# Softmax denominators of a fused attention and mixture-of-experts layer: key tiles added on GpSimd before one 512-column pass on TensorE

### Which function is being tuned?

```python
xn = _layernorm(x)
q, k, v = (proj(Wq), proj(Wk), proj(Wv))        # 16 heads of 32
q = q * cos + rotate_half(q) * sin
k = k * cos + rotate_half(k) * sin
scores = jnp.einsum('bhqd,bhkd->bhqk', q, k) / math.sqrt(HD)
scores = jnp.where(causal, -jnp.inf, scores)
attn = jax.nn.softmax(scores, axis=-1)
out = jnp.einsum('bhqk,bhkd->bhqd', attn, v)
out = jnp.einsum('bsh,oh->bso', out.transpose(0, 2, 1, 3).reshape(B, S, H), Wo)
...
g = jax.nn.silu(jnp.einsum('ech,ehi->eci', x_ec, w_gate))
u = jnp.einsum('ech,ehi->eci', x_ec, w_up)
y = jnp.einsum('eci,eih->ech', g * u, w_down)
...
x = x + attention(xn) + experts(xn)
```

### What was edited?

GpSimd adds the key tiles of the masked exponentials of a group into a new tile `acc` (one copy of 128 columns and adds of 384, 128 and 256 columns, each for 4 heads), right behind the masks of each unit. The row sums are then 4 matmuls of 512 columns over `acc` instead of 16 over `prob`. The values of a group are formed where its sums were, and the sums where the values were. The exponentials of the next group also wait for the adds. Leading waits on the masks go from the sums to the values.

```diff
@@ -620,6 +620,7 @@
         by_sin = sb("by_sin", [P, 2, S])
         v = sb("v", [P, NT, H])
         prob = sb("prob", [P, GH, PW])
+        acc = sb("acc", [P, GH, S])
         wo_out = prob[:, :, 0:H]
         wgu = sb("wgu", [P, 2, 2, KC, I])
         wdn = sb("wdn", [P, 2, IC, H])
@@ -654,7 +655,7 @@
         rope_read, sin_done, swap_done, qk_ready, v_ready = count("rope_read"), count("sin_done"), count("swap_done"), count("qk_ready"), count("v_ready")
         s_read, shift_hi, shift_lo, shift_in = count("s_read"), count("shift_hi"), count("shift_lo"), count("shift_in")
         exp_done, masked, pv_done = count("exp_done"), count("masked"), count("pv_done")
-        sum_done = count("sum_done")
+        sum_done, acc_done = count("sum_done"), count("acc_done")
         o_inv, o_ready, o_hi, o_lo = count("o_inv"), count("o_ready"), count("o_hi"), count("o_lo")
         wo_ready = count("wo_ready")
         gu_in, dn_in = count("gu_in"), count("dn_in")
@@ -841,6 +842,27 @@
                         nc.gpsimd.affine_select(out=view, in_=view, compare_op=ALU.is_ge, fill=0.0, base=0,
                                                 pattern=[[0, GH], [1, P]], channel_multiplier=-1).then_inc(masked, 1)
 
+                def key_sums(g, u):
+
+                    n = NG * i + g
+                    if u == 0:
+                        pool.wait_ge(sum_done, START + n)
+                        pool.wait_ge(masked, START + NT * n + 1)
+                        take_wait()
+                        nc.gpsimd.tensor_copy(acc[:, :, 0:P], prob[:, :, KOFF[0]:KOFF[0] + P]).then_inc(acc_done, 1)
+                    elif u == 1:
+                        pool.wait_ge(masked, START + NT * n + 3)
+                        nc.gpsimd.tensor_tensor(acc[:, :, P:S], prob[:, :, KOFF[0] + P:KOFF[0] + S],
+                                                prob[:, :, KOFF[1]:KOFF[1] + S - P], ALU.add).then_inc(acc_done, 1)
+                        pool.wait_ge(acc_done, START + NT * n + 2)
+                        nc.gpsimd.tensor_tensor(acc[:, :, 3 * P:S], acc[:, :, 3 * P:S],
+                                                prob[:, :, KOFF[3]:KOFF[3] + P], ALU.add).then_inc(acc_done, 1)
+                    else:
+                        pool.wait_ge(masked, START + NT * n + 4)
+                        pool.wait_ge(acc_done, START + NT * n + 3)
+                        nc.gpsimd.tensor_tensor(acc[:, :, 2 * P:S], acc[:, :, 2 * P:S],
+                                                prob[:, :, KOFF[2]:KOFF[2] + 2 * P], ALU.add).then_inc(acc_done, 1)
+
                 if is_first(i):
                     pool.wait_ge(table_ready, 1)
                     gather(0, 0)
@@ -853,10 +875,12 @@
                     if g:
                         scatter(g)
                     causal(g, 0)
+                    key_sums(g, 0)
                     if g and g < NG - 1:
                         add_expert(g, 1)
                     for u in range(1, UN):
                         causal(g, u)
+                        key_sums(g, u)
                 add_expert(NG - 1, 1)
                 pool.wait_ge(wo_ready, START + NT * (i + 2))
                 pool.wait_ge(added, FIRST + 16 * (ADDS * i + 2 * PAIRS))
@@ -887,6 +911,7 @@
                 def exps(g, u):
                     if u == 0:
                         act.wait_ge(pv_done, START + NG * i + g)
+                        act.wait_ge(acc_done, START + NT * (NG * i + g))
                         if g == 0:
                             act.wait_ge(added, FIRST + 16 * ADDS * i)
                     first = T_UNITS[u][0][0]
@@ -1133,13 +1158,18 @@
 
                 def values(g):
 
-                    heads(g, o_bank, lambda t, h: v[:, t, (GH * g + h) * HD:(GH * g + h + 1) * HD]).then_inc(pv_done, 1)
-
-                def sums(g):
-
                     pe.wait_ge(masked, START + NT * (NG * i + g + 1))
                     pe.wait_ge(o_ready, START + NG * i + g)
-                    heads(g, sum_bank, lambda t, h: ones[:]).then_inc(sum_done, 1)
+                    heads(g, o_bank, lambda t, h: v[:, t, (GH * g + h) * HD:(GH * g + h + 1) * HD]).then_inc(pv_done, 1)
+
+                def sums(g):
+
+                    pe.wait_ge(acc_done, START + NT * (NG * i + g + 1))
+                    pe.wait_ge(o_ready, START + NG * i + g)
+                    for h in range(GH):
+                        last = nc.tensor.matmul(sum_bank[h * HD:(h + 1) * HD, :], ones[:], acc[:, h], start=True,
+                                                stop=True, skip_group_check=True)
+                    last.then_inc(sum_done, 1)
 
                 def expert_down(g):
                     pe.wait_ge(heT_ready, START + PAIRS * i + g + 1)
@@ -1186,12 +1216,12 @@
                     scores(g, 0)
                     if g:
                         expert_turn(i, g)
-                        sums(g - 1)
+                        values(g - 1)
                     else:
                         project_values(1)
                     scores(g, 1)
                     if g:
-                        values(g - 1)
+                        sums(g - 1)
                     else:
                         project_values(2)
                     scores(g, 2)
@@ -1219,8 +1249,8 @@
                 if more:
                     expert_turn(i, PAIRS)
                 output(1, range(NG - 1))
+                values(NG - 1)
                 sums(NG - 1)
-                values(NG - 1)
                 output(2, range(NG - 1))
                 output(3, range(NG - 1))
                 pe.wait_ge(o_lo, START + NG * (i + 1))
```

More of the change, by code:

```diff
@@ L644, in stage_two @@
         pool_zero = sb("pool_zero", [P, 2])
-        pool_idle = sb("pool_idle2", [P, 48])
+        pool_idle = sb("pool_idle2", [P, 64])
         idle = sb("idle2", [P, 13 * NG])
@@ L1134, in values @@
                 def values(g):
+                    pe.wait_ge(masked, START + NT * (NG * i + g + 1))
+                    pe.wait_ge(o_ready, START + NG * i + g)
                     heads(g, o_bank, lambda t, h: v[:, t, (GH * g + h) * HD:(GH * g + h + 1) * HD]).then_inc(pv_done, 1)
                 def sums(g):
-                    pe.wait_ge(masked, START + NT * (NG * i + g + 1))
+                    pe.wait_ge(acc_done, START + NT * (NG * i + g + 1))
                     pe.wait_ge(o_ready, START + NG * i + g)
-                    heads(g, sum_bank, lambda t, h: ones[:]).then_inc(sum_done, 1)
+                    for h in range(GH):
+                        last = nc.tensor.matmul(sum_bank[h * HD:(h + 1) * HD, :], ones[:], acc[:, h], start=True,
+                                                stop=True, skip_group_check=True)
+                    last.then_inc(sum_done, 1)
                 def expert_down(g):
```

### What does the profiler show before the change?

How to read it: one execution, slowest core, us unless ns; L and a number is a source line. 1 busy time by engine, 2 the same in 40 slices (tenths; PEclk the granted TensorE clock), 3 DMA queues, 4 the chain that set the end, 5 groups by cost and what they waited for, 6 DMA issues and landing times.

```text
span 1508.6 us, 25778 instructions
## 1 busy us (share of the span) xinstructions
PE 1382.6 (92%) x9192; PEld 863.6 (57%) x9192; DVE 859.8 (57%) x2626; ACT 372.8 (25%) x745; POOL 418.7 (28%) x712
## 2 busy tenths in 40 slices
PE   5999989878999999999999999999999999999996
PEld 4777777664446644754474457545654574466444
DVE  6777677753464565556464656455645474637461
ACT  2222121101332124123312321242133303230321
POOL 0455454441331124023302320242023202221321
PEclk9999999979999999999999999999999999999997
DMA  6232323163764265526553546363637264661532
GB/s 209 97 112 84 112 84 126 43 205 125 223 221 116 84 224 192 177 66 217 161 183 98 192 144 183 98 210 127 185 126 235 75 184 144 227 172 46 192 92 32
DMA packets 140090, 219.66 MB, mean 146 GB/s; under 512 B 18640, under 2 KB 85968, under 8 KB 139936
## 3 DMA queue, kind: packets, MB, share of 16 engines
q1 hardware_dynamic: 123824, 192.28, 36.6%
q0 software_dynamic: 16144, 25.74, 9.4%
HBM read 184.30 MB, written 33.98 MB: 145 GB/s over the span
## 4 chain that ended last, share of the span: by engine, by line
PE 53%; issue 14%; DVE 7%; ACT 4%; DMA 1%; DVEq 0%; POOL 0%; ACTq 0%; SPq 0%
PE ring L56 15%; PE ring L1164 6%; PE ring L1105 6%; PE ea L1059 6%; PE eb L1149 6%; PE eb L1059 5%; DVE peak L985 3%; PE ring L1111 2%; ACT prob L896 2%; PE ring L1090 1%; ACT shift_t L921 1%; PE sum_bank L1129 1%; DVE ring L985 1%; PE o_bank L1129 1%; PE ring L1173 1%
## 5 line engine op out<-in xcount | busy, mean ns | idle before, releaser
L794 POOL TENSOR_TENSOR pool_idle<-pool_zero 128x1 f32<-128x1 f32 x264 | 70.7, 268 | 876.9 <-PE ea L1048 344.8
L985 DVE CUSTOM_DVE_ANT_0 ring<-ring,mask 128x384 f32<-128x384 f32 (+3 forms) x512 | 233.5, 522 | 73.9 <-issue 73.8
L896 ACT ACTIVATE prob<-ring 128x512 f32<-128x512 f32 (+1 forms) x384 | 170.9, 532 | 127.9 <-PE ring L1111 127.9
L1090 PE MATMUL ring<-qk 32*128 32x128 f32 (+3 forms) x1024 | 153.2, 469 | 15.1 <-ACT prob L896 13.0
L949 DVE SCALAR_TENSOR_TENSOR he<-he,ea 128x384 f32<-128x384 f32 x32 | 17.7, 554 | 241.6 <-ACT he L879 241.6
L76 POOL DMA_INDIRECT slots<-entry,row_u x128 | 134.6, 1052 | 37.3 <-issue 37.2
L992 DVE RECIPROCAL by_cos<-sum_bank 128x512 f32<-128x512 f32 x32 | 107.2, 3350 | 48.9 <-PE sum_bank L1129 48.9
L1090 PEld LDWEIGHTS ring<-qk 32*128 32x128 f32 x1024 | 80.6, 184 | 67.9 <-issue 34.1
L1105 PE MATMUL ring<-qk 32*128 32x512 f32 (+3 forms) x1024 | 104.9, 471 | 12.0 <-ACT shift_t L921 10.7
L1059 PE MATMUL ea<-wgu,xeT 128*64 128x384 f32 x512 | 107.7, 499 | 2.7 <-DMA wgu<-in_w_up 2.0
L1059 PE MATMUL eb<-wgu,xeT 128*64 128x384 f32 x512 | 104.5, 486 | 0.0
(11 more groups left out here) (163 smaller groups left out, 2523.0 us busy)
## 6 DMA issues: line engine op xcount, KB each, us to landing
wgu<-in_w_gate SPq DMA_DIRECT2D x64, 768.0 KB, 8.1
wgu<-in_w_up SPq DMA_DIRECT2D x64, 768.0 KB, 9.8
wdn<-in_w_down SPq DMA_DIRECT2D x64, 768.0 KB
x_in<-in_x SPq DMA_DIRECT2D x8, 1024.0 KB, 6.0
xn_rows<-xn SPq DMA_DIRECT2D x8, 1024.0 KB, 4.3
out_rows<-y_out SPq DMA_DIRECT2D x32, 256.0 KB, 2.0
x_rows<-xn_rows SPq DMA_DIRECT2D x8, 1024.0 KB, 8.7
out_rows<-prob POOLq DMA_DIRECT2D x8, 1024.0 KB, 12.7
```

The costliest lines, as they stand in the source:

```text
L896: nc.scalar.activation(prob[:, h, KOFF[first]:KOFF[first] + width], bank_of("t", g, u, h)[:, 0:width], ACT.Exp, scale=SCALE)\
L985: last = nc.vector.tensor_tensor_reduce(out=part, in0=part, in1=mask[:, S - width:S], scale=1.0, scalar=-3e38, op0=ALU.add, op1=ALU.max, a ...
L1090: last = nc.tensor.matmul(b[:, col:col + width], qk[rows, 0, g, t * P:(t + 1) * P], qk[rows, 1, g, 0:width], start=(n == 0), stop=True, sk ...
```

### How long did it take before?

| what | value |
|---|---|
| median of 3 runs | 1514.5 us |
| the profiled execution: time / span | 1510.58 us / 1508.6 us |
| TensorE busy | 1382.6 us, 92% of the span |
| VectorE busy | 859.8 us, 57% |
| ScalarE busy | 372.8 us, 25% |
| GpSimd busy | 418.7 us, 28% |
| matmuls of the row sums, 1024 instructions | 79.5 us busy |
| granted TensorE clock, mean | 0.972 |

### What was predicted before the run?

The prediction took TensorE, busy for 92% of the span, to bound the kernel. From 1514.5 us it added 74 us for late values and took off 7 us at sequence ends, about 1581 us; it predicted 1580 us, range 1540 to 1608 us.

### Faster or slower?

Slower: a run takes 9.1% more time than it did.

The changed kernel takes 1653.8 us (median of 4 runs, 1651.3 to 1654.3) where the kernel before, beside it, takes 1515.6 us: a ratio of 1.091 with a 95% interval of 1.089 to 1.093. It is 138 us slower. The profiled execution has a span of 1649.5 us, 140.9 us more than before.

The account below looks back on a forecast made before the run.

Parts of the forecast that it names:

- The direction: Whole kernel: the changed kernel is slower than the one before, chance 0.88.
- the main mechanism: Inner steps: GpSimd reaches the last mask only after adds of 4.4 us, so the values start 3.1 us late.
- The sums' gain lost in the inner steps: In 24 of 32 groups: the 1.3 us saved by shorter sums goes into TensorE's wait for VectorE's bank.
- The step that failed: 24 inner steps: values start at 874.9 us where sums started at 871.8 us; 3.1 us each, 74 us lost.
- The term with the wrong sign: 8 sequence ends: sums wait about 0.3 us, the pair of passes gets about 0.9 us shorter; 7 us gained.

### Why was the prediction wrong?

The forecast was 1580 us with a range up to 1608 us; 1653.8 us were measured. The direction and the main mechanism held, but it had less than half of the loss. The main cause of the 138 us is the adds that GpSimd works off ahead of the last mask, on which TensorE waits: with the adds cut to one column, 125 of the 138 us were gone.

**The main cause, forecast and found.** GpSimd masks the last tile of a group only after adds of 1536 and 512 elements per partition, and the values, which now come first, need that mask. The forecast put 4.4 us on the adds and 3.1 us on the wait in each of 24 steps, 74 us in all. The trace has 3.43 and 1.26 us (4.7 us) for the adds and 3.32 us more in front of the values, 80 us in all. That the two waits lie so close is in part luck: the forecast read one step, the third inner step of a sequence, and the mean is made of 2.6, 4.1 and 3.3 us in the first, second and third. With the adds cut to one column the kernel took 1528.7 us instead of 1653.8 us; with the last mask moved ahead of the full adds it took 1566.1 us. The Trainium skill, page "GPSIMD Engine Reference", section 3.1, has 4497 ns for an fp32 add of 2048 elements. This case's rows agree: 1.26, 2.35 and 3.43 us for 512, 1024 and 1536 elements lie on a line that gives an estimate of 4.5 us at 2048.

**The sums' gain lost in the inner steps, forecast and found.** The short sums save 1.27 us (1.3 us were forecast, with 2.2 us for the long ones, where the rows give 2.29 between starts), and the third score unit starts earlier by that and then waits for the banks that VectorE frees: it takes 2.92 us instead of 1.65. The stretch from the start of the second pass to the expert's down product is 3.94 us in both kernels.

**The step that failed: "That is 3.1 us in front of everything that follows in the step: 24 times 3.1 us is 74 us lost."** It took a wait of TensorE to cost its own length. In the changed kernel the granted clock falls from 1.00 to 0.50, from 2.4 to 1.2 GHz, while TensorE waits, and the values pass behind the wait takes 4.15 us instead of 2.46. That is 1.69 us in each of 24 steps, 41 us; the second score unit, 0.12 us longer, and the down product, 0.27 us longer, add 9 us. The down product's share does not hang on this wait: with the adds cut to one column it was 0.56 us. By the Trainium skill, page "TensorE: Matmul & The Clock Gate", Part 1, the throttled state of 1.2 GHz is the default one, and activity releases it. These falls agree: the clock is 0.50 while TensorE waits, and 1.00 again behind the values pass. With throwaway matmuls in the wait, the values took 2.28 us although they started as late as ever, and the kernel took 1624.2 us, 29.6 us less. The rest of the 50 us didn't come back: in that kernel the values started another 0.35 us later per step, and the down product took another 0.59 us, as the clock fell there in 12 of the 24 steps instead of 4.

**The term with the wrong sign: 7 us gained at the eight sequence ends.** The forecast counted the two passes there (0.9 us shorter; they end 0.65 us earlier) and not the chain behind the sums. Before, the reciprocal of the sums, 3.35 us on VectorE, ran beside the values pass, and at one end the last heads were ready at 905.8 us where TensorE came for them at 906.6 us. With the sums second they are late: TensorE waits 1.28 us for them and then for ScalarE, 0.66 us more on average than before. An end takes 1.54 us more, 11 us in the seven ends that a next sequence follows, which is 18 us off the forecast. With the places exchanged alone, and the waits that go with them, the kernel took 1530.9 us, 15.9 us more than before, 14 us of it at the ends: the exchange accounts for the loss there.

The four differences add up: 67 us forecast, 6 us for the wait, 50 us for the clock and 18 us for the ends make 141 us, as between the two profiled spans.

**What stays open.** With the adds cut to one column the kernel is still 0.8% slower than before, though TensorE does less and doesn't wait for GpSimd. About 5 us of it are the ends. The rest goes with the granted clock, which falls in some inner steps, and what brings a fall about was not isolated. The pass that stands behind the first score unit (the sums before, the values after) had falls before too, in 3 of 24 steps; with the adds cut to one column it has them in 8. The falls in the down product come only in the kernels with the short sums, in 4 to 12 of 24 steps, and in neither kernel with the long ones; that points to the short sums, or to the waits around them, and no run tells these two apart.

### What carries over to other kernels?

Work that is handed to an idle engine is priced by its place in that engine's list: what matters is which result the bounding engine needs next and how much now stands ahead of it, not the engine's busy share (41% here). A wait put in front of TensorE can cost more than its length, since the matmuls behind it may run at the lower clock: here 3.3 us of wait and another 1.8 us, while a wait of 1.28 us at the sequence ends left the granted clock at 1.00. Before two pieces on the bounding engine change places, follow what each of them starts elsewhere, such as a slow reciprocal, up to where its result is needed.

### What did the runs show of the hardware that was not expected?

- TensorE's clock fell to 1.2 GHz around waits of 2.3 us: in the first inner step of one sequence TensorE was idle for 0.44 us before the expert's transposes and for 2.29 us between them and the values, whose pass took 4.01 us.
- It also fell with TensorE all but busy: in the kernel with the adds cut to one column the granted clock was 0.52 between 1006 and 1009 us, with TensorE busy for 2.97 of the 3 us and for 1.59 of the 2 us ahead. The kernel before has the same between 822 and 825 us: 0.52 with TensorE busy throughout, and for 1.56 of the 2 us ahead. Runs of the kernel with the adds cut to one column spread over 27 us, the longer the lower their mean clock; those of the kernel before spread over 7 us.
- A copy of 512 float32 elements per partition took GpSimd 0.61 us and an add of the same size 1.26 us. Its masks of that size took 0.62 to 0.64 us in over half of the cases and 1.04 us or more in over a third.
- A reciprocal of 512 float32 elements per partition out of PSUM took VectorE 3.35 us, a multiplication of that size 0.69 us.
